# A graph layer on one core: the 13 bodies of the main loop written out instead of looped on the engines

**Profiler page.** One profiled execution on the slowest core, in us unless ns is written; L12 is line 12 of the kernel. 1 busy time (PEld: TensorE's weight loads), 2 busy tenths in 40 slices (PEclk: granted clock), 3 DMA queues, 4 the chain that ended last, 5 costly groups with the idle time before them and its releaser, 6 DMA issues.

```text
span 773.9 us, 22904 instructions
## 1 busy us (share of the span) xinstructions
PE 623.8 (81%) x7867; PEld 552.5 (71%) x7867; DVE 400.6 (52%) x1408; ACT 225.3 (29%) x366; POOL 555.6 (72%) x546
## 2 busy tenths in 40 slices
PE   1016788998889878888899788887988889879887
PEld 0004777897779767877688678776877787768787
DVE  5975335545545545445455454554545545545446
ACT  3863033213321333033212330332123303331110
POOL 8756777777777777777777777777777777777700
PEclk9999979989999999999999999999999999999989
DMA  8165445545545545544555445444545454445274
GB/s 221 42 207 164 138 141 146 178 141 153 172 145 160 163 130 159 170 145 152 148 173 151 145 145 178 143 146 145 178 145 146 145 180 144 147 142 178 76 199 140
DMA packets 83442, 118.42 MB, mean 153 GB/s; under 512 B 25902, under 2 KB 53414, under 8 KB 83426
## 3 DMA queue, kind: packets, MB, share of 16 engines
q1 hardware_dynamic: 57931, 65.89, 28.3%
q0 software_dynamic: 25024, 51.27, 22.5%
q10 hardware_dynamic: 470, 1.06, 0.5%
HBM read 110.18 MB, written 8.00 MB: 153 GB/s over the span
## 4 chain that ended last, share of the span: by engine, by line
PE 51%; POOL 14%; issue 14%; ACT 9%; DMA 6%; DVE 4%; POOLq 1%; ACTq 0%; DVEq 0%; SPq 0%
PE apply_ps L826 20%; PE win_ps L798 16%; POOL gathered L385 14%; ACT counts L454 7%; PE win_ps L805 5%; PE count_ps L814 4%; DMA gathered<-h_table,gather_idx 4%; PE turn_ps L745 2%; PE count_ps L873 2%; PE count_ps L874 1%; DMA h<-x 1%; DVE gathered L548 1%; ACT h L417 1%; PE turn_ps L738 1%; DMA h_table<-parts 1%
## 5 line engine op out<-in xcount | busy, mean ns | idle before, releaser
L385 POOL DMA_INDIRECT gathered<-h_table,gather_idx x520 | 513.9, 988 | 165.7 <-issue 158.7
L454 ACT CAST counts<-count_ps 128x650 bf16<-128x650 f32 x264 | 178.6, 745 | 497.2 <-PE count_ps L814 497.1
L826 PE MATMUL apply_ps<-counts,parts 128*128 128x130 bf16 x3822 | 257.1, 228 | 0.0
L826 PEld LDWEIGHTS apply_ps<-counts,parts 128*128 128x128 bf16 x3822 | 236.8, 102 | 0.0
L798 PE MATMUL win_ps<-hot,edge_rows 128*128 128x64 f32 x1560 | 205.4, 280 | 0.0
L798 PEld LDWEIGHTS win_ps<-hot,edge_rows 128*128 128x128 f32 x1560 | 193.6, 197 | 6.3 <-DVE acc L647 2.4
L814 PE MATMUL count_ps<-hot_code,hot_lo 128*128 128x325 bf16 x528 | 114.4, 317 | 67.5 <-ACT counts L454 52.9
L638 DVE TENSOR_TENSOR acc<-acc,win_ps 128x64 f32 (+1 forms) x156 | 41.2, 264 | 226.4 <-PE win_ps L805 194.5
L814 PEld LDWEIGHTS count_ps<-hot_code,hot_lo 128*128 128x128 bf16 x528 | 40.1, 102 | 128.6 <-ACT counts L454 114.5
L621 DVE TENSOR_SCALAR hot_code<-iota_h,code_t 128x650 bf16<-128x650 f16 x270 | 108.2, 401 | 0.3 <-issue 0.3
L610 DVE TENSOR_TENSOR hot<-rel_t,iota_f 128x320 f32<-128x320 f32 x160 | 76.9, 482 | 39.9 <-issue 21.6
(11 more groups left out here) (79 smaller groups left out, 192.6 us busy)
## 6 DMA issues: line engine op xcount, KB each, us to landing
edge_rows<-edge_attr SPq DMA_DIRECT2D x78, 640.0 KB
gathered<-h_table,gather_idx POOLq DMA_INDIRECT x520
h_table<-parts SPq DMA_DIRECT2D x5, 768.0 KB
out<-h SPq DMA_DIRECT2D x12, 256.0 KB
h<-x SPq DMA_DIRECT2D x5, 512.0 KB, 9.8
gather_idx<-src SPq DMA_DIRECT2D x54, 5.0 KB
h_table<-parts SPq DMA_DIRECT2D x1, 576.0 KB
edge_rows<-dst ACTq DMA_DIRECT2D x1, 390.0 KB
```

Of the source, the lines that this page charges most:

```text
L385: pool.indirect_dma_start(gathered[:, slot, j, :], None, h_dram, bass.IndirectOffsetOnAxis(ap=gather_idx[:, k, b, j:j + 1], axis=0),).then ...
L454: act.copy(counts[:, :, c, :].rearrange("p (a q) w -> p a q w", a=2), count_ps[:, 2 * (c % 2):2 * (c % 2) + 2, 0:HALF].rearrange("p a (q w ...
L826: last = pe.matmul(apply_ps[:, 0:TPR * CW], parts[:, m // PARTS, m % PARTS, :], counts[:, m // PARTS, :, :].rearrange("p t w -> p (t w)"), ...
```

**Starting point.**

- time, median of 3 runs: 779.5 us (778.85 to 780.13)
- the profiled execution's own time: 775.73 us
- its span: 773.9 us
- busy: PE / weight loads: 81% / 71% of the span
- busy: POOL: 72%
- busy: DVE / ACT: 52% / 29%
- granted TensorE clock, mean: 0.958
- DMA: 118.42 MB, mean 153 GB/s

**Reference program.**

```python
h = jnp.maximum(_layernorm(x, axis=-1), 0.0)            # x: 6250 x 128
agg_src  = segment_sum(h[src], dst, 6250)               # 100000 edges, dst sorted
agg_edge = segment_sum(edge_attr_128, dst, 6250)        # 100000 x 128
y = concatenate([h, agg_src, agg_edge], axis=1) @ W.T + b
out = x + relu(y)
```

**Change tried.** In the branch that these inputs take, the loops over the bodies on the five engines become Python loops, so that each of the 13 bodies is emitted with constant addresses, constant wait values and no branch. The order of the work on each engine is unchanged. The bases that VectorE loads into registers are still loaded, from constant places.

```diff
 # sync
-                with sp.Fori(0, BODIES) as i:
+                for i in range(BODIES):
                     for r in range(RPB):
-                        row = sp.snap(i * RPB + r)
+                        row = i * RPB + r
...
 # gpsimd
-                with pool.Fori(0, BODIES) as i:
+                for i in range(BODIES):
                     for k in range(GPB):
...
 # scalar
-                with act.Fori(0, BODIES) as i:
+                for i in range(BODIES):
                     stage(i)
...
 # vector
-                with dve.Fori(0, BODIES) as i:
+                for i in range(BODIES):
                     for q in range(STEPS):
...
 # tensor
-                with pe.Fori(0, BODIES) as i:
+                for i in range(BODIES):
                     for q in range(STEPS):
```

**Effect.** Run time stayed within half a per cent, up by 0.34%.

In 20 runs each, the kernel before took 777.45 us (median; 774.09 to 780.13) and the written-out one 779.81 us (774.59 to 783.73). The ratio is 1.0034, with a 95% interval of 1.0017 to 1.005: slower by 0.34%, or 2.4 us between the medians. Eight of the 20 new runs lie above 781 us, where none of before lies.

A forecast was written before the change was run, and what follows sets the result against it. GpSimd's gathers were taken to bound the kernel: 40 of 0.988 us and 40 gaps of 0.30 us, 51.5 us a body, untouched by the change. With 0 us counted from constant waits, it predicted 779 us, range 770 to 797.

The forecast's parts named there:

- 779 us, with no change as the likeliest outcome: Whole kernel: 779 us predicted, range 770 to 797; 24% faster, 43% within 0.2%, 33% slower.
- GpSimd sets the pace, and the loop costs it nothing: GpSimd's gathers: about 0.95 us each, 0.30 us gaps without a break; the loop's branch shows no time of its own.
- Constant waits save time on TensorE: Issue time between count copies: TensorE only comes earlier to the same wait; 0 us, at most 1 or 2 at loop ends.
- The added code is little; if TensorE stalls for it, 26 us: Instruction queues: 1 to 2 MB estimated, little beside 118 MB; stalls 2 us past TensorE's room in 13 bodies give 26 us.
- The slower outcome: TensorE stalling for code beyond its roughly 2 us of room: about 805 us; slower overall was given 33%.

**Why the prediction was right or wrong.**

The main cause lies in how TensorE waits. In a count, TensorE waits for VectorE's one-hots and for ScalarE's copy of an earlier count, and from the third count of a step on the copy ends last, by 0.66 us or more. In the looped kernel's trace the weight load of the count's first matmul carries the wait for the copy, in all 260 counts of the loop. Written out, that wait stands in a semaphore instruction ahead of it, in all 264 counts. Where TensorE waits for the copy, the matmul then starts 0.144 us after its end in place of 0.054 us, and the counting at the start of each of the 26 steps takes 8.62 us in place of 8.42 us. When the two waits of a count were swapped in the written-out kernel, counting took 8.38 us and the time was 1.0003 of before (0.9986 to 1.0021). When they were swapped in the looped kernel, nothing written out, counting took 8.70 us and the time was 1.0042 (1.0021 to 1.0063).

The steps of the prediction, one by one:

- 779 us, with no change as the likeliest outcome. The written-out kernel took 779.81 us, but that the two figures agree is luck: the kernel before stood at 779.5 us in its first three runs and at 777.45 us in 20, so the change made it slower by 0.34%, 2.4 us.
- GpSimd sets the pace, and the loop costs it nothing: right. The gap between gathers is 0.30 us in both kernels, and all 520 gathers took 672.18 us beside 672.04.
- Constant waits save time on TensorE, which then only comes earlier to its wait for gathered rows; 0 us from it, and at most 1 or 2 us at the two ends of the loop. This step failed, in two ways. Its sign was wrong: the constant waits cost 0.2 us a step, 5.2 us over 26 steps (26 x 0.20). And its zero was wrong. The 2 us that TensorE waits in a body were taken for room that swallows whatever is smaller, and 0.2 us a step are only 0.4 us a body; but with TensorE alone written out, and the gathers as before, the time was 1.004 of before (1.002 to 1.0061), and with TensorE alone looped it was 0.9995 (0.998 to 1.001).
- The added code is little; if TensorE stalls for it, 26 us. TensorE's packets of code rose from 8 to 64, and with the same 64 packets and the two waits swapped the time was that of before. The slower outcome came, but not in this way and not of this size.

The page shows TensorE's code as 1.05 MB in the 64 packets of q8, 16.4 KB each, and no loss came with them: with the waits swapped and the same 64 packets the ratio was 1.0003. Nor was code moved again for the later turns of the looped kernel: six of TensorE's 8 packets started by 121 us and the next one at 752 us, after the loop, though a body is an estimated 4.7 packets long (56 packets more for 12 bodies more). What the written-out stream did cost is the 0.09 us (0.144 against 0.054 us) from the copy's end to the matmul, where the wait that ends last stands in the semaphore instruction.

What stays open is how 5.2 us of TensorE's time become 2.4 us at the end. One way is shown in a pair of kernels with products added that keep TensorE busy and its clock up (0.997 written out, 0.988 looped). There TensorE has next to no room left. Written out, it falls further behind the gathers step by step, from 1.8 to 9.4 us; looped, it stays at 2.7 to 3.0 us; and the written-out one took 779.45 us, 1.7 us more. So the low clock is not needed for a loss.

In the kernels without these products TensorE makes lateness up again, from 7.3 us to 1.8 us within four steps of the written-out kernel's trace, so there it does not fall behind step by step. The 7.1 us at the end of the loop, beside 1.7 us before, came from the two steps of the last body, each with a stretch of 10.2 us at a granted clock of 0.50. The steps with over 10 us of counting are eight in that trace, six with TensorE alone written out and seven looped with the waits swapped; they are three in the trace before, five with TensorE alone looped and one written out with the waits swapped. So the slower kernels had more of them, but with one trace of each it is not shown that they make the loss: two of the slower kernels, TensorE alone written out and the looped one with the waits swapped, were on time at the end of the loop (1.7 and 1.8 us). The mean granted clock of all runs does not sort them either: it is 0.955 with TensorE alone written out and with TensorE alone looped, and 0.956 before. The length of the gathers' stream also differs from profile to profile, from 668.6 to 677.0 us, and single gathers after the first two take up to 1.66 us in place of 0.95. In the trace before 18 of these take over 1.18 us; each of the 18 overlaps VectorE's making of the windows' one-hots, as do only 179 of all 520. Which of these carries the mean cannot be told from one profile of each kernel.

**What to carry to other kernels.**

Where an instruction has several waits, look in the trace which one ends last and whether the instruction carries that one itself; here the order of two wait lines was worth as much as the whole change. Do not book a cost at zero because the engine idles for longer than that in each body: here 0.4 us a body, with some 2 us of waiting, came with 2.4 us in the end. Before a loop is written out, look whether the engine that sets the pace shows time for the loop; here it showed none, and there was nothing to gain.

**What the runs showed of the hardware.**

Here a wait that ends last cost about 0.09 us more in an instruction of its own than on the weight load of the matmul: 0.144 us written out against 0.055 us with the two waits swapped there, by the medians. When the waits were swapped in the looped kernel, a register instruction carried it, and it was 0.130 us in place of 0.054 us (copy's end 435.987 + 0.762 = 436.749 us, register instruction at 436.787 us, matmul at 436.879 us). Keeping TensorE's granted clock up with added products (0.988 in place of 0.958) gave the looped kernel no time: 777.76 us, ratio 0.9997, with its gathers 0.30 us apart as before. The looped kernel's TensorE code was not moved again in the later turns: the 8 packets of q8 started at 60 to 121 us and at 752 and 764 us, and none in between.
